# Sample's end rearranged: squares summed on DVE, roots spread ahead of a q, k, v step, first maxima between output products

**Profile.** How to read it: one execution, slowest core, us unless ns; L and a number is a source line. 1 busy time by engine, 2 the same in 40 slices (tenths; PEclk the granted TensorE clock), 3 DMA queues, 4 the chain that set the end, 5 groups by cost and what they waited for, 6 DMA issues and landing times.

```text
span 5301.8 us, 77153 instructions
## 1 busy us (share of the span) xinstructions
PE 4766.5 (90%) x20580; PEld 2355.1 (44%) x20580; DVE 3335.8 (63%) x5959; ACT 2973.2 (56%) x5294; POOL 1833.2 (35%) x2360
## 2 busy tenths in 40 slices
PE   5999789999899978999889987999988998799998
PEld 3333444454433344444443334444444334444544
DVE  3554578785455367878445537878844553787873
ACT  2444477674344457777434436767633443777773
POOL 2000255554200035556410014555541001455553
PEclk8999789999799979999989997999988998799998
DMA  2000000000100000000100000000000000000010
GB/s 89 1 0 0 3 9 22 21 23 31 45 0 0 0 3 17 15 29 15 39 37 0 0 0 5 15 21 23 21 33 37 0 0 0 5 15 29 15 41 24
DMA packets 39105, 90.11 MB, mean 17 GB/s; under 512 B 5024, under 2 KB 5248, under 8 KB 37760
## 3 DMA queue, kind: packets, MB, share of 16 engines
q1 hardware_dynamic: 38784, 86.21, 4.8%
HBM read 52.64 MB, written 25.17 MB: 15 GB/s over the span
## 4 chain that ended last, share of the span: by engine, by line
PE 68%; issue 12%; DVE 10%; ACT 6%; POOL 3%; DMA 1%; ACTq 0%; DVEq 0%; POOLq 0%; SPq 0%
PE ps L533 16%; PE ps L697 10%; PE ps L684 8%; PE ps L506 5%; PE ps L618 4%; PE ps L517 4%; PE ps L480 3%; PE ps L773 3%; PE ps L778 3%; DVE ps L1727 2%; PE ps L747 1%; POOL arena L1402 1%; PE ps L757 1%; PE ps L791 1%; DVE arena L1811 1%
## 5 line engine op out<-in xcount | busy, mean ns | idle before, releaser
L533 PE MATMUL ps<-arena 128*97 128x512 f32 x2048 | 1057.5, 600 | 45.2 <-ACT arena L1230 45.2
L1230 ACT ACTIVATE arena<-ps 128x512 f32<-128x512 f32 x1024 | 603.7, 596 | 832.1 <-PE ps L517 829.9
L1727 DVE SCALAR_TENSOR_TENSOR ps<-arena,vec,ps 128x512 f32<-128x512 f32 x1344 | 915.2, 746 | 57.9 <-ACT ps L1129 53.6
L1658 DVE TENSOR_REDUCE maxes<-ps 128x1 f32<-128x512 f32 x896 | 591.8, 687 | 440.4 <-PE ps L480 436.4
L1529 POOL TENSOR_TENSOR x_sample<-x_sample,arena 128x512 f32 x96 | 121.6, 1267 | 1670.3 <-ACT arena L1221 1670.3
L618 PE MATMUL ps<-x_sample,w_in 128*128 128x512 f32 (+1 forms) x1344 | 630.6, 607 | 6.0 <-ACT arena L1115 5.6
L697 PE MATMUL ps<-arena,w_out 128*128 128x512 f32 x1152 | 537.9, 619 | 36.2 <-DVEq L1861 21.8
L684 PE MATMUL ps<-x_sample,w_in 128*128 128x512 f32 x1152 | 526.6, 597 | 0.0
L1402 POOL TENSOR_TENSOR arena<-arena 128x384 f32<-128x384 f32 x256 | 272.2, 1063 | 713.0 <-ACT arena L946 713.0
L533 PEld LDWEIGHTS ps<-arena 128*97 128x97 f32 x2048 | 326.3, 165 | 367.9 <-ACT arena L1230 166.8
L1339 POOL TENSOR_TENSOR arena<-arena 128x512 f32<-128x512 f32 x256 | 336.6, 1315 | 410.8 <-ACT arena L1142 408.5
(11 more groups left out here) (206 smaller groups left out, 7636.1 us busy)
## 6 DMA issues: line engine op xcount, KB each, us to landing
out<-x_sample SPq DMA_DIRECT2D x96, 256.0 KB, 2.0
x_sample<-x SPq DMA_DIRECT2D x96, 256.0 KB, 3.1
w_in<-win SPq DMA_DIRECT2D x4, 2496.0 KB, 11.5
arena<-arena SPq DMA_DIRECT2D x64, 128.0 KB, 2.4
x_sample<-x SPq DMA_DIRECT2D x3, 2048.0 KB, 12.1
arena<-x SPq DMA_DIRECT2D x24, 256.0 KB, 4.6
arena<-wproj SPq DMA_DIRECT2D x4, 576.0 KB, 5.8
w_out<-wout SPq DMA_DIRECT2D x1, 1152.0 KB, 18.5
```

The costliest lines, as they stand in the source:

```text
L533: mm = nc.tensor.matmul(ps[0:97, bass.ds(out_bank(qb), 1), :].rearrange("p a n -> p (a n)"), v_t[:, st - 1, :], p_sb[:, (st - 1) % 4, :], ...
L1230: nc.scalar.activation(p_sb[:, st % 4, :], ps[:, st % 2, :], ACT.Exp, scale=QK ** -0.5).then_inc(s["exps"], 1)
L1658: V.tensor_reduce(maxes[:, n // NB, n % NB:n % NB + 1], ps[:, 2 + n % 2, :], AX.X, ALU.max)\
L1727: ins = V.scalar_tensor_tensor(shaped(acc[:, t, :], ROWS, W) if last else bank, pre[:, t, dy:dy + ROWS, dx:dx + W], vec[:, V_CW + 9 * t + ...
```

**Timings so far.**

| what | before |
|---|---|
| median of 3 runs | 5302.49 us (5302.09 to 5302.99) |
| profiled execution, its own time | 5303.58 us |
| its span | 5301.8 us |
| mean granted TensorE clock | 0.935 of full |
| PE, DVE, ACT, POOL busy | 90%, 63%, 56%, 35% |
| chain that ended last: PE, issue, DVE, ACT, POOL | 68%, 12%, 10%, 6%, 3% |

**Task.**

```python
# layer 0 on gn(x): xn = layernorm over the first 96 channels; q, k (16 wide), v (96) = bn(w_qkv @ xn)
attn = softmax(einsum('bcn,bcm->bnm', q, k) * scale)      # 4096 x 4096 per sample
out = einsum('bcn,bmn->bcm', v, attn)
x = x + bn(w_proj @ relu(concat([out, x_skip])))
# layer 1 on gn(x)
z, xBC, dt = split(useq @ in_proj_w.T)
xBC = silu(depthwise_conv3x3(xBC) + conv_b)               # x, Bm, Cm
y = chunk_scan(x, softplus(dt + dt_bias), A, Bm, Cm) + D * x
mu, var = mean(y, -1), variance(y, -1)                    # over 768
y = ((y - mu) / sqrt(var + EPS) * norm_w + norm_b) * z
x = x + (y @ out_proj_w.T)
```

**Change tried.** The sum of the squares at the sample's end moves from GpSimd to DVE. On TensorE the spread of the roots comes right behind the variance, ahead of step 2 of `prep`; on DVE the scales and gates come ahead of step 2's part. The first output product no longer waits for the bank of the second, and step 4 comes ahead of the second. Eight of the 32 first maxima are computed between the products of the second and third output, through one PSUM bank; the rest lie four to a step. The statistics of the next sample's last blocks move from the last block's unit 6 to unit 4 (`NU // 2`). TensorE's arrival at a barrier and its wait for the last residual move to the loop's head.

```diff
--- before.py
+++ after.py
@@ -267,7 +267,9 @@
         block = ctx.enter_context(nc.Block())
         MEETS = 3
         K1 = 5
-        MAX_IN = {5: (0, 1), 6: (2,), 7: (3, 4), 8: (5,), 9: (6,), 10: (7,)}
+        EARLY_T = ((0, 2, 3, 5), (0, 1, 3, 4))
+        EARLY = (0, 4)
+        MAX_IN = {k: (k - 3,) for k in range(5, 11)}
 
         def own(eng):
 
@@ -280,7 +282,7 @@
 
         def all_there(eng, meets):
 
-            eng.wait_ge(s["met"], ONE + 5 * meets)
+            eng.wait_ge(s["met"], ONE + 5 * meets + 5)
             own(eng)
 
         def meet(eng, b, n):
@@ -305,6 +307,7 @@
                 sp.dma_start(dst[:], from_[:]).then_inc(s["weights_loaded"], 16)
             for dst, from_ in ((wall_raw, wall), (bn_rows, bnrow)):
                 sp.dma_start(dst, from_[:]).then_inc(s["weights_loaded"], 16)
+            arrive(sp)
             with sp.Fori(0, B) as b:
 
                 sp.dma_start(w_proj, wproj[:]).then_inc(s["attw_loaded"], 16)
@@ -444,6 +447,13 @@
                 nc.tensor.matmul(ps[:, MAX0[n % 2], :], q_st[0:QR, mt * P:(mt + 1) * P],
                                  k_st[0:QR, u * TB:(u + 1) * TB], start=True, stop=True).then_inc(s["max_scores"], 1)
 
+        def early_max_pe(pe, b, n):
+
+            pe.wait_ge(s["max_read"], ONE + NB * NC * NB * b + n)
+            pe.wait_ge(s["tok_ready"], ONE + NB * b + K1 - 1)
+            nc.tensor.matmul(ps[:, 3, :], q_st[0:QR, n % NC * P:(n % NC + 1) * P], k_st[0:QR, n // NC * TB:(n // NC + 1) * TB],
+                             start=True, stop=True).then_inc(s["max_scores"], 1)
+
         def prep_pe(pe, b, k):
 
             if k < NB:
@@ -454,6 +464,8 @@
                     half = (k + 1) % 2
                     pe.wait_ge(s[f"x_block{half}"], ONE + 16 * CT * (NB // 2) * b)
                 centre_pe(pe, b, k + 1)
+            if k == K1:
+                pe.wait_ge(s["out_read"], ONE + CT * NB * b)
             firsts = MAX_IN.get(k, ())
             for u in firsts[:1]:
                 first_max_pe(pe, b, u, 0)
@@ -685,18 +697,21 @@
                                       xs_[:, k, bass.ds(i * TB, TB)], start=(k == 0), stop=(k == CT - 1))
             mm.then_inc(s["pj_mm"], 1)
 
-        def out_pe(pe, it, m):
+        def out_pe(pe, it, m, early=None):
 
             name = f"o{m}"
             pj_wait(pe, it, name)
-            if m == 0:
+            if m == 0 and not (isinstance(it.i, int) and it.i == NB):
                 pj_wait(pe, it, "o1")
             for t in range(NT):
                 if m == 0 and isinstance(it.i, int) and it.i == NB:
                     pe.wait_ge(s["gated"], ONE + NT * it.b + t + 1)
                 mm = nc.tensor.matmul(ps[:, it.bank(name), :], w_out[:, t, m * P:(m + 1) * P], yc[:, t, :],
                                       start=(t == 0), stop=(t == NT - 1))
-            mm.then_inc(s["pj_mm"], 1)
+                if t == NT - 1:
+                    mm.then_inc(s["pj_mm"], 1)
+                if early is not None and t in EARLY_T[m - 1]:
+                    early_max_pe(pe, early, EARLY_T[m - 1].index(t) + EARLY[m - 1])
 
         def item_pe(pe, it, G, name):
 
@@ -836,8 +851,11 @@
             first_centre_pe(pe, 0)
             for k in range(K1):
                 prep_pe(pe, 0, k)
+            for n in range(8):
+                early_max_pe(pe, 0, n)
             with pe.Fori(0, B) as b:
-                pe.wait_ge(s["out_read"], ONE + CT * NB * b)
+                arrive(pe)
+                pe.wait_ge(s["max_read"], ONE + NB * NC * NB * b + 8)
                 for k in range(K1, NB + 3):
                     prep_pe(pe, b, k)
                 all_there(pe, MEETS * b)
@@ -916,14 +934,13 @@
                 prep_pe(pe, b1, 1)
                 pj_wait(pe, it, "R")
                 variance_pe(pe, G - 1, it.bank("R"), 0).then_inc(s["extra_mm"], 1)
+                spread_root_pe(pe, it, G - 1)
                 prep_pe(pe, b1, 2)
-                spread_root_pe(pe, it, G - 1)
                 prep_pe(pe, b1, 3)
                 out_pe(pe, it, 0)
-                out_pe(pe, it, 1)
                 prep_pe(pe, b1, 4)
-                out_pe(pe, it, 2)
-                arrive(pe)
+                out_pe(pe, it, 1, b1)
+                out_pe(pe, it, 2, b1)
 
 
 
@@ -1201,6 +1218,7 @@
             xc_act(act, 0, 0)
             for k in range(K1):
                 prep_act(act, 0, k)
+            arrive(act)
             with act.Fori(0, B) as b:
                 for k in range(K1, NB + 3):
                     prep_act(act, b, k)
@@ -1515,6 +1533,7 @@
             ones_pool(pool, 0)
             for k in range(K1):
                 prep_pool(pool, 0, k, step)
+            arrive(pool)
             with pool.Fori(0, B) as b:
                 step.enter(pool.snap(b * POOL_ALL + 3 * (K1 - 1)))
                 for k in range(K1, NB + 1):
@@ -1552,7 +1571,6 @@
                 pool.wait_ge(s["sum1_ready"], ONE + NC * NB * b + NC * NB)
                 own(pool)
                 ones_pool(pool, b1)
-                squares_pool(pool, b * NB + NB - 1, 1, NT)
                 step.enter(pool.snap(b * POOL_ALL + POOL_ALL))
                 for k in range(K1):
                     prep_pool(pool, b1, k, step)
@@ -1633,6 +1651,23 @@
                 n = NC * u + mt
                 dve.wait_ge(s["max_scores"], ONE + NB * NC * NB * b + n + 1)
                 V.tensor_reduce(maxes[:, mt, u:u + 1], ps[:, MAX0[n % 2], :], AX.X, ALU.max).then_inc(s["max_read"], 1)
+
+        def early_max_dve(dve, b, lo, hi):
+
+            for n in range(lo, hi):
+                dve.wait_ge(s["max_scores"], ONE + NB * NC * NB * b + n + 1)
+                V.tensor_reduce(maxes[:, n % NC, n // NC:n // NC + 1], ps[:, 3, :], AX.X, ALU.max)\
+                    .then_inc(s["max_read"], 1)
+
+        def squares_dve(dve, Gp):
+
+            for t in range(1, NT):
+                dve.wait_ge(s["sq_ready"], ONE + NT * Gp + t + 1)
+                if t == 1:
+                    V.tensor_tensor(row2, scratch[:, 0, :], scratch[:, 1, :], ALU.add).then_inc(s["sq_taken"], 2)
+                else:
+                    dve.wait_ge(s["sq_taken"], ONE + NT * Gp + t)
+                    V.tensor_tensor(row2, row2, scratch[:, t % 4, :], ALU.add).then_inc(s["sq_taken"], 1)
 
         def prep_dve(dve, b, k):
 
@@ -1920,7 +1955,7 @@
                         state_dve(dve, G, u - 1)
                         if i == NB - 1 and u == NU:
                             arrive(dve)
-                        if i == NB - 1 and u == NU - 2:
+                        if i == NB - 1 and u == NU // 2:
                             for n in range(CT):
                                 x_stats_dve(dve, b, i - 2, n)
                             for n in range(2 * CT):
@@ -1995,7 +2030,9 @@
             cen_b_dve(dve, 0)
             for k in range(K1):
                 prep_dve(dve, 0, k)
+            early_max_dve(dve, 0, 0, 8)
             V_PRE = step.n
+            arrive(dve)
             with dve.Fori(0, B) as b:
                 for k in range(K1, NB + 3):
                     prep_dve(dve, b, k)
@@ -2070,21 +2107,24 @@
                 centre_dve(dve, it, G - 1)
                 all_there(dve, MEETS * b + 2)
                 prep_dve(dve, b1, 0)
+                squares_dve(dve, G - 1)
                 prep_dve(dve, b1, 1)
                 dve.wait_ge(s["extra_mm"], ONE + 3 * b + 3)
                 var_take(dve, G - 1, it.bank("R"), 0)
                 root_dve(dve, G - 1)
-                prep_dve(dve, b1, 2)
                 for t in range(NT):
                     scale_dve(dve, it, G - 1, t)
                     dve.wait_ge(s["y_scaled"], ONE + NT * (G - 1) + t + 1)
                     dve.wait_ge(s["z_kept"], ONE + NT * b + t + 1)
                     V.scalar_tensor_tensor(yc[:, t, :], yc[:, t, :], vec[:, V_NB + t:V_NB + t + 1], acc[:, t, :],
                                            ALU.add, ALU.mult).then_inc(s["gated"], 1)
+                prep_dve(dve, b1, 2)
                 prep_dve(dve, b1, 3)
                 residual(dve, it, G - 1, 0)
+                prep_dve(dve, b1, 4)
+                early_max_dve(dve, b1, 0, 4)
                 residual(dve, it, G - 1, 1)
-                prep_dve(dve, b1, 4)
+                early_max_dve(dve, b1, 4, 8)
                 residual(dve, it, G - 1, 2)
                 arrive(dve)
```

**After the run.** About level: a run takes 0.37% less time than it did.

| | before | after |
|---|---|---|
| median of 6 runs | 5302.74 us (5298.96 to 5305.32) | 5282.49 us (5279.65 to 5288.85) |
| ratio | | 0.9963, 95% interval 0.9950 to 0.9975 |
| profiled execution, its own time | 5303.58 us | 5283.91 us |
| its span | 5301.8 us | 5281.9 us |
| mean granted TensorE clock | 0.935 | 0.935 |

The account below looks back on a forecast made before the run. The prediction held that no engine is full at a sample's end, where TensorE waits for chains that cross engines. It summed 5302 - 24 (ends) - 12 (maxima) - 8 (statistics) to about 5258 us, range 5224 to 5290.

Parts of the forecast that it names:

- The sample's end: At each sample's end: squares on DVE and the earlier spread of the roots save 6 us, four times, 24 us.
- The variance: At the sample's end: squares on DVE end some 3 us sooner, which frees about 2 us in the sequence.
- The scales: At the sample's end: with the roots spread earlier, the twelve scale and gate operations begin some 8 us sooner.
- The 5.44 us wait: At the sample's end: the output products' 5.44 us wait on the scale and gate operations goes.
- The eight early maxima: Among the output products: eight early score products with their single bank add about 2.5 us.
- also stays: At the sample's end: TensorE's slow stretch around the variance, where it mostly waits, stays; no size given.
- The statistics: In the last block: statistics four units earlier save 2 us net, four times, 8 us.
- the delayed scales: In the last block: earlier statistics delay the scales, whose bank a z product needs, so most comes back.
- The maxima: Behind the loop's start: eight go ahead, the rest four to a step; 5.5 us for three samples, together 12 us.
- The first sample: Before the first loop: its eight early maxima are done one by one in front, about 4 us lost.
- The way to a loss: Statistics stall TensorE by 7 us, clock costs 4, early maxima 5: about 5310 us; chance of slower 0.05.

**Why the direction was right and the size was not.**

An end is counted here from the copy of the centring bias, its first step, to the last output product.

The main cause of the outcome: the gain forecast for the sample's ends didn't come, since TensorE ran 30.7 us of each rearranged end at its lower clock, where the old end had 20.5 us of it. Forecast were 24 us from the ends, 12 us from the maxima and 8 us from the statistics; measured are 5 us lost in the ends, 22 us won with the maxima, and 2 us won in the last block, where the statistics moved. With idle products in TensorE's gaps, which keep the clock at 1.00 through the end, the whole change took 5231.81 us. With the part on the maxima alone the kernel took 5284.51 us, as fast as the whole change (5282.49 us). That the miss isn't larger is luck: the maxima gave nearly twice what was forecast for them, and that paid for the ends.

- **The sample's end, forecast 6 us shorter, measured 1.3 us longer: this is the step that failed.** The dependences were read rightly. The variance was to begin 2 us sooner with the squares on DVE, and it does where the clock holds: 10.46 us behind the centring bias with the gaps filled, 12.44 before the change. The scales were to begin 8 us sooner; they begin 3.4 us sooner behind the bias, and 9.3 us with the gaps filled. The 5.44 us wait ahead of the output products is gone. The eight early maxima were to cost about 2.5 us and cost 2.3 (products two and three took 13.0 us, not 10.7; both at full clock). The mistake was to say that TensorE's slow stretch "also stays", as if it were a fixed size. It began 3.3 us behind the bias in place of 9.5 us, so the first two q, k, v steps and the variance ran at half pace and the variance came 2.3 us later than before (14.77 us). And it lasted to 1362.4 us, so the work that was moved into the old wait ran at half pace there: from the spread of the roots to the first output product are 12.6 us, with 7.2 us at the full clock (1346.54 to 1353.73 us). With the gaps filled in both kernels the rearranged end is 5.9 us shorter than the old one (42.50 against 48.42 us), which is the 6 us of the forecast; with the statistics alone put back it is 2.8 us shorter (50.25 against 53.06 us).
- **The statistics, forecast 2 us shorter a sample: 0.57 us in their block, and 4.1 us lost behind it.** The forecast that the delayed scales would give most of it back held: a stop of 3.36 us became one of 4.23 us at another place. What no term of the forecast had is the effect on the clock in the next stretch. With the statistics alone put back the kernel took 5269.90 us, 12.6 us less, with the clock's fall where it had been before the change.
- **The maxima, forecast 12 us, measured 22 us.** A later sample gives 7.5 us, not 5.5: its loop start is 9.0 us shorter, 1.3 us of it in the pause between the last output product and the next step, and 1.5 us come back in the attention. The forecast counted eight times 0.61 us and little for the spread. How much of the rest is overlap of products and maxima, and how much is clock, no run separates: from the first loop start into the attention TensorE is at the lower clock for 37.5 us before and for 30.7 us after. The first sample was to lose 4 us; its start differs by 0.3 us in the two profiles. That isn't settled, since the start took 111.8 us in another profile with the old start (the kernel before with idle products), and 119.7 us in one with the new start (the changed kernel with them).
- **The way to a loss** that the prediction named, the statistics stopping TensorE and its clock falling, did happen in part; not in that block, which got shorter, but some 50 us later, in the sample's end, and the maxima paid for it.

That the clock and not the chain over the other engines sets the end is shown by the changed kernel with idle products: its ends take 42.5 us in place of 54.3. Why the same wait of 1.43 us, behind the same instructions, is followed by half clock in the changed kernel and by 6.6 us more of full clock with the statistics put back is not shown: the two differ only in the block ahead (a stop of 4.23 us at 1280 us and a low stretch of 3.4 us there, against a stop of 3.36 us at 1302 us and a low stretch of 6.8 us), and so the end begins 0.45 us earlier in the changed kernel (1328.42 against 1328.87 us). Whether the place of the stop or this shift of the end moves the fall, no run separates. The four ends of either kernel repeat the fall to 0.02 us, but they aren't four independent trials: in the changed kernel the ends lie 1297.05 to 1297.07 us apart, though the attention and first blocks between them vary by 1.1 us.

The Trainium skill (TensorE: Matmul & The Clock Gate, "What's actually happening") says that a gate sets the clock by how busy TensorE has been recently. The filled gaps agree, 1.00 through an end that had 0.72. But the busy time that a profile reports doesn't tell it: TensorE is shown busy for 28.02 of those 30.75 us at 0.50.

**What to carry to other kernels.**

Before costing work that is to be moved into a wait of TensorE, read the granted clock of that stretch: the same eight products took 2.05 us at the lower clock and 1.14 us at the full one, and moving other engines' work in the block ahead can move the clock's fall. Where TensorE waits in short gaps that can't be closed, idle products in a free bank were worth 51 us in the changed kernel and 17 us in the kernel before, against 20 us for the rearrangement; so a rearrangement should be judged with the clock held as well. Part by part runs are needed: of this change one part alone gave as much as the whole, and one was a loss.

**What was not expected of the hardware.**

- A stretch of 30.75 us at a granted clock of 0.50 in which TensorE is recorded busy for 91% of the time.
- Moving the statistics in the block ahead, and with them TensorE's stop from 1302 to 1280 us, shifts the clock's fall in the sample's end from 9.5 to 3.3 us behind the end's start, in all four samples.
- The spacing of the ends takes few values: 1303.9 us before, 1297.1 us after, 1293.7 and 1290.2 us with the statistics put back, though the attention and first blocks alone vary by more than 3 us within a kernel. Why is not shown. So a gain of a part of a microsecond in one stretch may not show in a sample's length.
- 25 idle products an end, 4.7 us of TensorE's time, shorten the end by 11.8 us.
